# Local attention stream: q and k projected at the head of the tick, values product between the turns and the scores, rotation ahead of the residual

## The edit

On TensorE, the projection of the own tile's q and k moves from behind the attention output's turn (`ot`) to the head of the tick; the values product moves from beside the probabilities' turn (`pt`) to behind `ot` and, in tick 3, the last third of the up-projection; the scores move ahead of the output projection. On ScalarE, the squares of the own tile move ahead of the eviction of the turned q and k (`heads`), and the eviction of v ahead of that of the turned probabilities in every tick. On VectorE, the rotation moves ahead of the last `hidden` and the residual. No operation is added, dropped or changed in size.

```diff
--- before.py
+++ after.py
@@ -1032,6 +1032,8 @@
                         own, turned, out = tile(step, r, 0, depth), tile(step, r, PT, depth), tile(step, r, OT, depth)
                         scored = tile(step, r, TQ, depth)
                         ffn, ending = group(step, FFN, depth), group(step, DOWN, depth)
+                        if own:
+                            qk(own, ffn if r == 3 else None)
                         if scored:
                             tq(scored)
                         if out:
@@ -1042,28 +1044,20 @@
                             if r == 3 and ffn:
                                 pe.wait_ge(zT_ready, ffn.g + 1)
                             ot(out)
-                        if own:
-                            qk(own, ffn if r == 3 else None)
                         if r == 3 and ffn:
                             up(ffn, 2)
+                        if own:
+                            values(own)
+                        if scored:
+                            scores(scored)
                         if out:
                             project(out)
-                        if scored:
-                            scores(scored)
-                        if r == 3:
-                            if own:
-                                values(own)
-                            if turned:
-                                pt(turned, ffn)
-                            if ahead := group(step, -1, depth):
-                                if out:
-                                    pe.wait_ge(h1_ready, out.t + 1)
-                                t1(ahead)
-                        else:
-                            if turned:
-                                pt(turned, None)
-                            if own:
-                                values(own)
+                        if turned:
+                            pt(turned, ffn if r == 3 else None)
+                        if r == 3 and (ahead := group(step, -1, depth)):
+                            if out:
+                                pe.wait_ge(h1_ready, out.t + 1)
+                            t1(ahead)
                         if r == 2 and ffn:
                             t3(ffn, out)
                         if r == 0 and ending:
@@ -1143,27 +1137,21 @@
                         if r == 3 and ffn:
                             gates(ffn, 0)
                             gates(ffn, 1)
+                        if own:
+                            squares(own)
                         if scored:
                             heads(scored)
                         if out := tile(step, r, OT, depth):
                             attention_out(out)
+                        if r == 3 and ffn:
+                            gates(ffn, 2)
+                            act.preload_act_table(ACT.Exp)
                         if own:
-                            squares(own)
-                        if r == 3:
-                            if ffn:
-                                gates(ffn, 2)
-                                act.preload_act_table(ACT.Exp)
-                            if own:
-                                values(own)
-                            if turned:
-                                turned_out(turned)
-                            if ahead := group(step, -1, depth):
-                                columns(ahead)
-                        else:
-                            if turned:
-                                turned_out(turned)
-                            if own:
-                                values(own)
+                            values(own)
+                        if turned:
+                            turned_out(turned)
+                        if r == 3 and (ahead := group(step, -1, depth)):
+                            columns(ahead)
                         if r == 2 and ffn:
                             t3(ffn)
                         if scored:
@@ -1273,12 +1261,12 @@
                             totals(turned)
                         if (ahead := tile(step, r, -2 * G, depth)) and ahead.depth == 0:
                             normalised(ahead)
+                        if own:
+                            rotate(own)
                         if r == 3 and ffn:
                             hidden(ffn, 2)
                         if ended:
                             residual(ended)
-                        if own:
-                            rotate(own)
                         if scored := tile(step, r, TQ, depth):
                             tops(scored)
                         if r == 0 and (ending := group(step, DOWN, depth)):
```

## The computation

```python
def _layer(x, wqkv, qs, ksc, wo, lg, lb, w1, b1, w2, b2):   # 8 heads of 64, window 64
    h = shift_token(x)
    q, k, v = jnp.split(h @ wqkv, 3, axis=-1)               # then to heads
    q, k = l2norm(q) * qs, l2norm(k) * ksc
    q, k = rotary_xpos(q, k)
    o = local_attention(q, k, v)                            # each block of 64 rows: itself and the block before
    x = x + o @ wo
    h = layernorm(shift_token(x)) * lg + lb
    a, g = jnp.split(h @ w1 + b1, 2, axis=-1)
    return x + (a * gelu(g)) @ w2 + b2
```

## The kernel as it stood

| | before |
|---|---|
| median of 3 runs | 3870.0 us |
| profiled execution, its own time / span | 3871.83 us / 3870.0 us |
| TensorE matmul (PE) busy | 3286.9 us, 85% |
| TensorE weight load (PEld) busy | 2096.2 us, 54% |
| VectorE (DVE) busy | 2134.3 us, 55% |
| ScalarE (ACT) busy | 2102.9 us, 54% |
| GpSimd (POOL) busy | 1493.1 us, 39% |

### Its profile

The page is one execution under the profiler, slowest core; times in us unless marked ns, Lnnn a source line. Parts: engine busy times, 40 slices in busy tenths (PEclk is TensorE's granted clock), DMA queues, the critical chain, the costliest instruction groups (busy, mean ns, idle before and its releaser), DMA issues. The chain is left out here.

```text
span 3870.0 us, 78199 instructions
## 1 busy us (share of the span) xinstructions
PE 3286.9 (85%) x29124; PEld 2096.2 (54%) x29124; DVE 2134.3 (55%) x4332; ACT 2102.9 (54%) x3388; POOL 1493.1 (39%) x1220
## 2 busy tenths in 40 slices
PE   6599998678888888669999999999995888888885
PEld 4222223445566665436666666666663556656563
DVE  4100002377777777455555555555555877777774
ACT  2499997245555555345555555555552455555552
POOL 1100000165666656223333333333332766666661
PEclk9799999899999999889999999999997999999998
DMA  1122221111111111000000000000002111111111
GB/s 32 24 38 39 36 39 21 59 32 32 28 33 32 34 30 30 12 12 9 5 6 7 6 7 6 7 5 8 5 7 66 31 33 30 31 33 29 31 30 31
DMA packets 124411, 95.80 MB, mean 25 GB/s; under 512 B 80448, under 2 KB 100544, under 8 KB 123968
## 3 DMA queue, kind: packets, MB, share of 16 engines
q1 hardware_dynamic: 122784, 89.41, 10.5%
q10 hardware_dynamic: 1440, 3.80, 0.3%
HBM read 22.90 MB, written 2.10 MB: 6 GB/s over the span
## 5 line engine op out<-in xcount | busy, mean ns | idle before, releaser
L1724 POOL TENSOR_SCALAR e<-e,inv 128x768 f32<-128x768 f32 (+7 forms) x512 | 375.1, 745 | 845.2 <-DVE inv L1620 845.2
L1689 ACT ACTIVATE e<-e,nmax 128x768 f32<-128x768 f32 (+7 forms) x512 | 396.2, 774 | 434.5 <-DVE e L1615 432.0
L867 POOL TENSOR_TENSOR rot<-cosine,sine 128x1024 f32<-128x1024 f32 x128 | 301.8, 2358 | 592.1 <-DVE sine L1202 592.1
L530 ACT ACTIVATE e<-slot 128x1024 f32<-128x1024 f32 x512 | 472.5, 1093 | 38.1 <-PE slot L466 38.1
L1615 DVE TENSOR_SCALAR_CACHE_REDUCE e<-slot 128x768 f32<-128x768 f32 (+7 forms) x512 | 375.6, 753 | 161.5 <-PE slot L1525 161.5
L1536 PE MATMUL slot<-ident,e 128*128 128x128 f32 x2304 | 354.7, 281 | 32.6 <-DVE eT L1608 28.3
L874 POOL TENSOR_TENSOR inv_norm<-floored,minus_half 128x16 f32<-128x16 f32 x128 | 374.1, 2922 | 10.6
L1519 PE MATMUL slot<-key,q 64*128 64x512 f32 (+3 forms) x1536 | 317.2, 518 | 38.2 <-DVE e L1615 36.9
L1608 DVE COPY eT<-slot 128x512 f32<-128x512 f32 (+3 forms) x384 | 237.7, 619 | 149.7 <-PE slot L1536 149.7
L1536 PEld LDWEIGHTS slot<-ident,e 128*128 128x128 f32 x2304 | 251.6, 141 | 113.2 <-issue 47.8
L1549 PE MATMUL slot<-eT,v 128*64 128x128 f32 x4608 | 307.9, 278 | 0.0
(11 more groups left out here) (158 smaller groups left out, 6367.1 us busy)
## 6 DMA issues: line engine op xcount, KB each, us to landing
v_mix<-v SPq DMA_DIRECT2D x256, 128.0 KB, 2.3
w_qkv<-in_causal_w_dram SPq DMA_DIRECT2D x32, 192.0 KB
query<-q_hi SPq DMA_DIRECT2D x128, 32.0 KB
keys<-q_hi SPq DMA_DIRECT2D x128, 32.0 KB
query<-q_lo SPq DMA_DIRECT2D x128, 32.0 KB
keys<-q_lo SPq DMA_DIRECT2D x128, 32.0 KB
hs<-H SPq DMA_DIRECT2D x32, 128.0 KB
h1s<-H SPq DMA_DIRECT2D x32, 128.0 KB
```

The costliest lines, as they stand in the source:

```text
L530: act.activation(e[n % E_RING][:], c.slots[n % RING][:].rearrange(flat), ACT.Exp, scale=2 * SCALE).then_inc(e_ready, 1)
L867: pool.tensor_tensor(rot[:, a.j, :, :].rearrange(flat), cosine[:], sine[:], ALU.add).then_inc(rot_ready, 1)
L1689: act.activation(part, part, ACT.Exp, bias=nmax[:, n, h:h + 1], scale=-1.0, accum_out=total[:, n, h:h + 1]).then_inc(e_ready, 1)
L1724: pool.tensor_scalar(part, part, inv[:, n, h:h + 1], 1.0, ALU.mult, ALU.mult).then_inc(scaled, 1)
```

## Expected

The prediction took TensorE as the nearest limit, idle 6.7 us a step; with 2.7 left idle, 4.0 us a step over 32 steps saves 128 us, so 3870 less 128 is 3742 us, range 3690 to 3810.

## Measured

The edit saved 3.6% of the run time.

The changed kernel takes 3731.72 us (median of 4 runs, 3730.91 to 3732.18) beside 3870.66 us for the kernel before (median of 4, 3862.85 to 3882.05): a ratio of 0.9639, 95% interval 0.9614 to 0.9663, or 138.9 us less. The profiled execution took 3731.51 us, its span 3729.7 us.

A forecast was written before the change was run, and what follows sets the result against it.

The forecast's parts named there:

- TensorE is the nearest limit: Both local passes: TensorE busy 43.7 of a step's 50.4 us, idle 6.7, at most about 214 us over 32 steps.
- the 3.3 us: Next tick's turn of q and k on TensorE: waits 3.3 us a step for the tops' subtraction on VectorE.
- The rotation fills VectorE's wait for the output projection: VectorE: the rotation, ahead of the residual, fills its 5.7 us a step wait; tops end before the next tick needs them.
- The early projection of q and k also covers the attention output's late arrival: TensorE, head of the tick: projecting q and k covers the attention output's late arrival; no size of its own given.
- About 2.7 us a step stay idle: TensorE: 1.0 us idle in the second tick, 0.5 each in third and fourth, 0.7 for handovers; 2.7 of 6.7 left.
- 4.0 us a step over 32 steps, 128 us: Both local passes: TensorE's idle time shrinks by 4.0 us a step, over 32 steps 128 us, giving 3742 us.
- The pair, early q and k and early rotation, carries the gain: TensorE and VectorE: q and k projected at the tick's head, rotation ahead of the residual; no separate size given.
- v's 0.50 us eviction in the third tick: Third tick: the early values product takes v's eviction, 0.50 us, off the tick's path.
- The way to the other side: ScalarE: early squares delay the scores 1 us every tick, adding 64 us, 3934 us; chance 0.07 slower by over 0.5%.

## Review

### Why the prediction came out, and the step in it that missed

The main cause of the 139 us: TensorE no longer stands idle at two places of each tick, because TensorE, ScalarE and VectorE all come to q and k earlier. Ahead of the turn of q and k, which needs the tops (the scores' row maxima and their subtraction) done, TensorE's wait fell from 40.9 to 1.6 us in the second pass. VectorE's rotation of q and k runs earlier, so the tops end in time: TensorE projects q and k first, ScalarE squares them first, and VectorE rotates while TensorE makes the turns, scores and output projection, instead of standing idle for the residual's input. The rotation starts 3.1 to 3.4 us into a tick instead of 4.4 to 8.3 us. Ahead of the turn of the attention output, TensorE's wait fell from 46.1 to 4.8 us: that output comes hardly sooner in the tick, but TensorE now projects q and k meanwhile. A full step shrinks from 51.3 to 46.8 us on average. That the early start is needed, a run shows: with ScalarE's squares alone put back behind its evictions, TensorE's and VectorE's lists untouched, the kernel took 3907 us beside 3875 for the kernel before in the same set of runs: the whole gain and 32 us more are lost. How much the cover of the attention output gives by itself, no run separates; its share is read from the waits.

Point by point:

- *TensorE is the nearest limit, idle for 6.7 us a step, because VectorE ends late and the turn of q and k waits 3.3 us a step for the tops.* Right in the main. The idle time fell to 3.0 us with TensorE's work unchanged. But the 3.3 us count the wait at both ends of the step; one step has 2.1. Another 2.7 us were ahead of the attention output's turn and 1.9 ahead of the weighting of v, for v or the turned probabilities. The split by tick was less exact too: the stretch read as the third tick began 1.3 us before that tick's first turn, so part of its idle time was the second tick's. Measured from first matmul to first matmul, the fourth tick won 2.9 us, the second 1.4, the third 0.1, and the first lost 0.2.
- *The rotation fills VectorE's wait for the output projection, and the tops end in time.* Right: that wait fell from 84.3 to 27.4 us in the second pass. The Trainium skill, "PSUM — Partial Sum Buffer", section "Engine vs sequencer instructions", says that VectorE's queue is strictly first in, first out. The traces agree: with only the rotation moved, one output projection ended at about 3300.0 us, and the residual that needed it ran at 3303.71, behind a rotation that had itself waited 2.18 us for the squares.
- *The early projection of q and k also covers the attention output's late arrival.* Right, and larger than its one sentence suggests: 46.1 to 4.8 us in the second pass, as much as the wait for the tops.
- *About 2.7 us a step stay idle: 1.0 in the second tick's wait for the turned probabilities, 0.5 each in the third and fourth, 0.7 for handovers.* Near: the step read after the change has 3.0 us, 1.1 of it in that wait in the second tick and 0.7 each in the third and fourth, where a small turn of 0.6 us fills part of the 1.1. About 0.5 is left for the rest.
- *4.0 us a step over 32 steps, 128 us.* The total was close, the count less so, and that the two misses nearly cancel is luck: 26 full intervals won 4.6 us each, 119 us, and the passes' starts and ends the other 20. The step that I had read before was one of the short ones, 50.4 beside a mean of 51.3.
- *The pair, early q and k and early rotation, carries the gain; the values product's new place counts as v's 0.50 us eviction in the third tick and as a cost; the scores' new place ahead of the output projection is not counted at all.* This is the step that missed. The pair alone took 3842 us, a gain of 33 us. It removes both of TensorE's waits named above, but with the squares ahead of its evictions ScalarE delivers the turned attention output late, and TensorE waits 1.3 to 1.7 us for it in three ticks of four, 67.9 us in the second pass. Scores ahead of the output projection cover that (to 3779 us), and the values product then covers the scores' own wait for the evictions of q and k (to 3732 us; with it alone put back the scores wait 0.8 us in each of three ticks). So these two moves are together worth 110 us on top of the pair, by covering a wait that the pair itself makes and that has no term in the sum. They are worth nothing without the early q and k: with the rotation early and q and k late, the kernel took 3888 us without the two moves and 3889 with them. The sum came out because it counted what stays idle with every move in place, not because it knew what each move gives.
- *The way to the other side: the squares ahead of the evictions delay the scores by 1 us a tick.* The delay is real: with the values product back behind the scores they wait 0.8 us in three ticks of four. The change carries its own filler for it.

The early rotation and the early q and k need each other. With only the rotation moved the kernel took 3888 us: VectorE waits 8.7 us a step for squares that come too late, and the residual, now behind the rotation, holds up TensorE's down-projection and turns. With everything but the rotation moved it took 4054 us: the residual waits for an output projection that has moved to the back of the tick, the rotation behind it, and the next projection of q and k waits 3.5 us for its bank. The early q and k alone, with the values product and the scores in their old places, was not run.

### What to carry to other kernels

Where engines run fixed lists tied by semaphores, order is one decision across all of them: here the early rotation without the early q and k made the kernel 0.4% slower, the new order of TensorE and ScalarE without the early rotation 4.8% slower, and together, with fillers, they gave 3.6%. Put first, on every engine along its way, the work that feeds the longest chain of the tick; then look at what that pushes back, and put independent work of the same length in front of whatever waits for it. Price a move by the wait that it covers in the new order, not by the idle time it would have filled in the old one.

The Trainium skill, "Perfetto Trace Analysis", section "Optimization Strategy", advises to find the gaps on the limiting engine and make the dependencies that end them start sooner. The traces agree: one of the two gaps on TensorE ended with the tops, and what helped was an earlier start three stages up, at the squares. The other, ahead of the attention output's turn, was not ended sooner but filled, with the projection of q and k.

### What the runs showed that I had not expected

The place of one operation on ScalarE, an engine busy for about half of the span, moved the time by about 175 us (3731.72 to 3907.44 us, with the squares alone moved behind the evictions): by its order an engine with nearly half its time free set the pace of the whole. And the step's length became more regular: the same interval of the first and the second pass differs by up to 1.8 us in the kernel before and by less than 0.1 us in the changed one. Within a pass the intervals still vary, from 50.4 to 53.1 us before and from 46.3 to 48.2 after (the last of each pass aside).
